# The next image's first convolution at the end of an image's program, its gate convolutions later, and set-up loads awaited in three groups

## The chip, the cores and the metric

The kernel runs on one core of one Trainium2 chip. The metric is the device time of one execution in microseconds (us); lower is better. The engines are PE (TensorE), DVE (VectorE), ACT (ScalarE), POOL (GpSimd) and SP, whose queue issues every data transfer here.

## What is computed

Eight images of 512 channels by 32 x 32 pixels go through two layers, each image by itself.

```python
x = x + _L0_conv_ref(_gn(x), ...)      # layer 0
t = _to_tokens(x)
t = t + _L1_attn_ref(_ln_t(t), ...)    # layer 1: 8-head attention over 1024 tokens
t = t + _L1_ffn_ref(_ln_t(t), ...)     # Haar low band -> 2048 hidden (GELU) -> 256
```

Inside layer 0, `xz = conv1x1(gn(x), in_w, in_b)` is split in two. The first half, through a further 1x1 convolution c1, gives f1 (256 channels x 1024), on which three levels of selective scans run; the second half is the gate z, used only near the layer's end: `out = out1 * silu(z)`.

## The kernel before, in words

A set-up block runs once, then a loop `nc.Fori(0, B)` runs one program per image. Each engine has its own instruction stream, written out by hand; they meet only through counted semaphores (`signal(...)` is one that is counted per image), and at the end of each image all engines meet at a barrier, at which SP also waits for the output's stores (`stored`), and the image's semaphores are cleared. Nothing of the next image is issued before that barrier except what the program itself puts there: `load_ahead` (L435) fetches the next image into XP, and `group_norm` with `group_means` and `group_std` (L440 to L474) normalize it into XN, which is thus finished some time before the image's end.

The set-up folds weights: `wf` (in-projection times c1, L503, copied at L564), its bias `f1_b` (L507, L567), the attention bias `o_b` (L510, L569), and `w1`, the interpolation folded into fc1 (L518, evicted by ACT at L532 and L535). All 20 loads count on one semaphore `weights_in`, and PE, ACT and DVE wait for all of them. The first image is normalized last, and it reaches SBUF through two loads issued behind the 20.

An image's program begins with `conv_in(wf, n)` for n = 0 to 3 (L630): the four 128 x 512 tiles of f1, four matmuls each, into PSUM banks 0 to 3, which ACT copies into F1 (`keep_in`, L1000). Four more tiles with `wz` (the gate) go to banks 4 to 7 and are kept in Z. Between them stand `project` (L654, the scan's inputs from F1), `keep_dt` and `keep_rows` on ACT (L1021, L1025, L1028), `spread_dt` (L658), and ACT's `steps(0)` (L1040), from which the softplus on DVE, `first_low`, and then the scans follow.

The scans are 96 units u of 16 states in 6 groups. For each 512-wide step t, PE broadcasts a row into a ring of banks 4 to 7 (`b_row`, L679), DVE multiplies it (`drive`, L1344) and scans it (`scan`, L1364), POOL weighs it (L1662), and PE adds the states up (`sum_states`, L704). PE's list in the first units also has the pieces of the 2 x 2 convolution (`conv_2x2`, L647). The order on PE is:

```python
for u in range(N_UNITS):
    while ahead < min(STEP_AT[u + 1] + 2, N_STEPS):
        b_row(ahead)
        ahead += 1
    if u >= 2:
        sum_states(u - 2)
    for piece in CONV_AFTER.get(u, ()):
        conv_2x2(*piece)
```

`b_row(t)` waits for `z_act(t + 1)` while t is under 4, since the gate's tiles share the ring's banks, and for `scanned(t - 3)` after that. An image ends with the MLP: PE's last product is fc2 (L990), DVE adds it to the image (L1606 to L1613), and SP stores it (L621).

## Time and profile before

| what | value |
|---|---|
| median of 3 runs | 6269.99 us (6260.96 to 6272.57) |
| the profiled execution | 6269.39 us, its span 6267.7 us |
| PE busy | 5485.6 us, 88% |
| DVE busy | 4428.2 us, 71% |
| POOL busy | 3158.7 us, 50% |
| ACT busy | 2531.8 us, 40% |
| mean granted TensorE clock | 0.967 |

The span runs from the first to the last instruction. The busy shares are means over stages that differ: in the attention and the MLP PE is busy nearly all the time, in the scans it is DVE. The loop starts at 93.26 us, the second image's program at 861.30 us. Matmuls of 128 x 512 in f32 appear as two records each, so that `x32` is 16 matmuls; a record of a run of them takes 0.43 us at the full clock and twice that at half.

### The profile page before, as it was taken

How to read it: one execution, taken by the hardware profiler on the slowest of the kernel's cores; microseconds unless marked ns; L12 is line 12 of the kernel's file. 1: busy time of each engine (PE TensorE's matmuls, PEld its weight loads, DVE VectorE, ACT ScalarE, POOL GpSimd, SP SyncE). 2: the span in 40 equal slices, each digit the busy share in tenths (PEclk: the TensorE clock that was granted, in tenths of full speed). 3: DMA queues.
4: the chain of work that ended last, by engine and by line, in shares of the span. 5: the costliest groups of instructions: out<-in, count | busy, mean ns of one | idle time of the engine just before them, and what ended most of it. 6: DMA issues, size and time to landing. Idle time of an engine off the chain costs nothing. (4 is left out here: it accounts for less than half of the span.)

```text
span 6267.7 us, 51912 instructions
## 1 busy us (share of the span) xinstructions
PE 5485.6 (88%) x17760; PEld 2535.7 (40%) x17760; DVE 4428.2 (71%) x5786; ACT 2531.8 (40%) x3396; POOL 3158.7 (50%) x1524
## 2 busy tenths in 40 slices
PE   6879988799888998789987899878998789977899
PEld 3333443344434344343443434334443344433444
DVE  2985659856598665976659675696656967579675
ACT  2533335333453333533345333453334534344342
POOL 0863518635285442854438443383534835358352
PEclk9999999999999999999999999999999999999999
DMA  3420024200241002410024100240003400034001
GB/s 129 145 84 0 1 89 144 74 0 6 96 142 64 1 27 84 143 54 0 27 93 147 41 0 27 104 146 30 1 27 112 155 14 1 27 123 147 11 1 41
DMA packets 101754, 401.01 MB, mean 64 GB/s; under 512 B 11464, under 2 KB 12512, under 8 KB 96864
## 3 DMA queue, kind: packets, MB, share of 16 engines
q1 hardware_dynamic: 101440, 397.20, 18.0%
q8 instruction: 151, 2.47, 0.2%
q14 instruction: 163, 1.34, 0.1%
HBM read 379.16 MB, written 17.99 MB: 63 GB/s over the span
## 5 line engine op out<-in xcount | busy, mean ns | idle before, releaser
L1662 POOL TENSOR_TENSOR arena<-arena 128x1024 f32<-128x1024 f32 x512 | 1205.3, 2359 | 1214.9 <-DVE arena L1364 1051.6
L1702 POOL TENSOR_TENSOR arena<-arena 128x1024 f32<-128x1024 f32 x448 | 1079.0, 2408 | 1153.9 <-ACT arena L1285 1098.9
L1364 DVE TENSOR_TENSOR_SCAN arena<-arena,ps 128x512 f32<-128x512 f32 x1024 | 1266.4, 1237 | 0.2
L704 PE MATMUL ps<-arena,ident 128*128 128x512 f32 x2048 | 991.0, 604 | 18.2 <-POOL arena L1662 18.2
L1097 ACT ACTIVATE arena<-arena,vecs 128x1024 f32<-128x1024 f32 x512 | 587.3, 1147 | 640.7 <-DVE arena L1364 637.5
L1285 ACT ACTIVATE arena<-ps 128x1024 f32<-128x1024 f32 x512 | 519.4, 1024 | 665.8 <-PE ps L891 648.0
L1521 DVE TENSOR_REDUCE maxima<-ps 128x1 f32<-128x1024 f32 x512 | 607.6, 1220 | 245.2 <-PE ps L868 240.7
L1344 DVE TENSOR_TENSOR ps<-arena,ps 128x512 f32<-128x512 f32 x1024 | 687.4, 672 | 34.0 <-PE ps L679 30.8
L679 PE MATMUL ps<-scans,sel 96*128 96x512 bf16 x1024 | 378.2, 400 | 362.0 <-DVE arena L1364 335.9
L889 PE MATMUL ps<-qk_parts 128*128 128x512 f32 x2048 | 621.5, 426 | 24.7 <-DVE arena L1534 14.8
L704 PEld LDWEIGHTS ps<-arena,ident 128*128 128x128 f32 x2048 | 391.2, 194 | 330.2 <-issue 266.6
L901 PE MATMUL ps<-arena 128*64 128x512 f32 x2048 | 522.5, 611 | 0.0
L889 PEld LDWEIGHTS ps<-qk_parts 128*128 128x128 f32 x2048 | 350.0, 191 | 381.3 <-issue 197.0
L1667 POOL TENSOR_TENSOR arena<-arena 128x1024 f32<-128x1024 f32 (+1 forms) x256 | 393.1, 1543 | 168.6 <-DVE arena L1370 112.1
L858 PE MATMUL ps<-arena,wqkv 128*128 128x512 f32 x1024 | 462.4, 598 | 5.5 <-ACT arena L1252 5.5
L1370 DVE TENSOR_TENSOR_SCAN arena<-arena,ps 128x64 f32<-128x64 f32 (+1 forms) x1024 | 411.9, 464 | 35.2 <-ACT arena L1100 23.7
L707 PE MATMUL ps<-arena,ident 128*128 128x128 f32 (+1 forms) x1024 | 340.1, 456 | 86.2 <-POOL arena L1667 83.8
L679 PEld LDWEIGHTS ps<-scans,sel 96*128 96x128 bf16 x1024 | 100.0, 100 | 731.3 <-DVE arena L1364 661.0
L1539 DVE RECIPROCAL arena<-ps 128x512 f32<-128x512 f32 x64 | 214.9, 3357 | 234.6 <-PE ps L909 234.6
L1509 DVE SCALAR_TENSOR_TENSOR qk_parts<-ps,vecs,qk_parts 64x1024 fp32r<-64x1024 f32 x128 | 164.3, 1284 | 285.3 <-ACT qk_parts L1267 283.2
L1267 ACT ACTIVATE qk_parts<-ps,vecs 64x1024 fp32r<-64x1024 f32 x128 | 142.0, 1109 | 487.7 <-PE ps L858 486.1
L858 PEld LDWEIGHTS ps<-arena,wqkv 128*128 128x128 f32 x1024 | 189.3, 193 | 245.9 <-issue 233.8
(169 smaller groups left out, 7448.0 us busy)
## 6 DMA issues: line engine op xcount, KB each, us to landing
arena<-c_rows SPq DMA_DIRECT2D x552, 512.0 KB, 3.6
arena<-in_x SPq DMA_DIRECT2D x34, 1024.0 KB, 8.7
arena<-in_fc SPq DMA_DIRECT2D x8, 2048.0 KB, 13.3
out<-arena SPq DMA_DIRECT2D x32, 512.0 KB, 2.8
arena<-in_proj SPq DMA_DIRECT2D x9, 1024.0 KB, 4.8
scans<-in_c SPq DMA_DIRECT2D x8, 1024.0 KB, 5.6
arena<-in_c SPq DMA_DIRECT2D x8, 1024.0 KB, 8.4
arena<-in_fc SPq DMA_DIRECT2D x1, 4096.0 KB
```

What stands on the lines that cost most here:

```text
L679: mm = pe.matmul(ring(t), sel[:, n, :], SPL[0:96, g.x_col + cs.start:g.x_col + cs.stop], start=True, stop=True)
L704: mm = pe.matmul(out, ident[:], HC[:, u % 3, BANK * k:BANK * k + BANK], start=False, stop=n == N_STATE - 1)
L858: mm = pe.matmul(ps[:, bank + j, :], wqkv[:, ct, P * h:P * h + P], TN[:, ct, cs], start=ct == 0, stop=ct == CT - 1)
L889: pe.matmul(ps[:, bank + j, :], k, q[:, cs], start=part == 0, stop=False)
L901: mm = pe.matmul(ps[64 * j:64 * j + 64, 6, :], V[:, kt, HD * h:HD * h + HD], PR[:, i % 4, cs], start=kt == 0, stop=kt == KT - 1)
L1097: nc.scalar.activation(DECAY[:, u % 2, :], DELTA[:, g.col:g.col + L1], ACT.Exp, scale=vecs[:, a:a + 1]).then_inc(decay.sem, 1)
L1285: nc.scalar.activation(PR[:, i % 4, :], double_bank(("scores", h, kt), slice(0, P)), ACT.Exp, scale=SCALE)\
L1344: nc.vector.tensor_tensor(row, DU[:, at:at + BANK], row, ALU.mult).then_inc(driven.sem, 1)
L1364: ins = nc.vector.tensor_tensor_scan(h[:, cs][:, w], DECAY[:, u % 2, cs][:, w], ring(t)[:, w], start, ALU.mult, ALU.add)
L1521: nc.vector.tensor_reduce(maxima[:, e, 2 * (qt // 4), qt % 4:qt % 4 + 1], double_bank(("smax", h, qt), slice(0, P)), AX_X, ALU.max)\
L1662: ins = nc.gpsimd.tensor_tensor(HC[:, u % 3, :], H[:, u % 3, :], CB[:, j % 3, :], ALU.mult)
L1702: nc.gpsimd.tensor_tensor(sums, PR[:, 0, :] if kt == 1 else sums, PR[:, i % 4, :], ALU.add).then_inc(den_pool.sem, 1)
```

## The change

- **End of an image.** The four f1 tiles are issued by PE right behind fc2, for the next image (`scans_conv`, waiting for the normalized image, `gn_next["dve"](20)`), and kept by ACT (`keep_scans`) behind the norm's last steps; ACT waits for them before the barrier. The image's program begins with `project`.
- **Gate tiles.** Tiles 0 to 2 are made behind the first `spread_dt`, into banks 4 to 6; tile 3 goes to bank 3, half of it in unit 0 and half in unit 1, and is kept by ACT in unit 2. `b_row(3)` no longer waits for it. The first item's delta times input (`DU_FIRST`) gets a place of its own, since XN is still read.
- **Set-up.** The first image is loaded first, then four loads on `conv_in`, two on `hidden_in` and 14 on `weights_in`. The norm, the folding of wf and its bias run first, then w1, then the attention bias, then the first image's four f1 tiles. `S_FC1` moves to another region.

```diff
@@ -254,6 +254,7 @@
+        DU_FIRST = region(37344, [L1])
@@ -292,7 +293,7 @@
-        S_FC1 = region(2560, [CT, HID])
+        S_FC1 = region(30720, [CT, HID])
@@ -307,12 +308,16 @@
+        conv_in = sem("conv_in")
+        hidden_in = sem("hidden_in")
...
+        first_pe = sem("first_pe")
+        first_act = sem("first_act")
@@ -444,6 +449,17 @@
+        def scans_conv(pe, n):
+
+            j, o = divmod(n, DT)
+            for ct in range(CT):
+                mm = pe.matmul(ps[:, n, :], wf[:, ct, P * o:P * o + P], XN[:, ct, BANK * j:BANK * j + BANK], start=ct == 0, stop=ct == CT - 1)
+            return mm
+
+        def keep_scans(n):
+            j, o = divmod(n, DT)
+            return nc.scalar.activation(F1[:, o, BANK * j:BANK * j + BANK], ps[:, n, :], ACT.Identity, bias=f1_b[:, o:o + 1])
+
@@ -475,41 +491,43 @@
-        W_ALL = 16 * 20
+        W_ALL = 16 * 14
...
+                load_ahead(sp, gn_first, t["x"][0])
+                for dst, src in [(gmat[:], t["gmat"]), (S_INW, t["in_x"]), (S_C1, t["c1"]), (vecs[:], t["vecs"])]:
+                    sp.dma_start(dst, src).then_inc(conv_in, 16)
+                for dst, src in [(S_U, t["up"]), (S_FC1, t["fc1"])]:
+                    sp.dma_start(dst, src).then_inc(hidden_in, 16)
...
-                    (S_INW, t["in_x"]), (S_C1, t["c1"]), (S_U, t["up"]), (S_FC1, t["fc1"]), (vecs[:], t["vecs"]), (ident[:], t["ident"]),
-                    (gmat[:], t["gmat"]), (S_SEL[0:96], t["sel"]), (S_NEG, t["neg"]), (mask4[:], t["mask4"]),
-                    (wz[:], t["in_z"]), (wout[:], t["out"]), (wqkv[:], t["qkv"]), (S_PROJ, t["proj"]),
-                    (xw[1][:], t["xw1"]), (xw[2][:], t["xw2"]), (xw[3][:], t["xw3"]),
-                    (dtw[1][DT_ROW:DT_ROW + R_DT, :], t["dtw1"]), (dtw[2][DT_ROW:DT_ROW + R_DT, :], t["dtw2"]),
-                    (dtw[3][DT_ROW:DT_ROW + R_DT, :], t["dtw3"]),
+                    (ident[:], t["ident"]), (S_PROJ, t["proj"]), (S_SEL[0:96], t["sel"]), (S_NEG, t["neg"]), (mask4[:], t["mask4"]),
+                    (wz[:], t["in_z"]), (xw[1][:], t["xw1"]), (dtw[1][DT_ROW:DT_ROW + R_DT, :], t["dtw1"]),
+                    (xw[2][:], t["xw2"]), (dtw[2][DT_ROW:DT_ROW + R_DT, :], t["dtw2"]),
+                    (xw[3][:], t["xw3"]), (dtw[3][DT_ROW:DT_ROW + R_DT, :], t["dtw3"]), (wout[:], t["out"]), (wqkv[:], t["qkv"]),
...
-                load_ahead(sp, gn_first, t["x"][0])
...
-                sp.wait_ge(setup_pe, SETUP_PE)
+                sp.wait_ge(setup_pe, SETUP_PE + 1)
...
-                pe.wait_ge(weights_in, W_ALL)
+                pe.wait_ge(conv_in, 64)
...
-                        pe.matmul(ps[:, 4, o:o + 1], S_C1[:, m, P * o:P * o + P], vec("in_bx", m), start=m == 0, stop=m == DT - 1)
-                for o in range(CT):
-                    for m in range(CT):
-                        mm = pe.matmul(ps[:, 4, 2 + o:3 + o], S_PROJ[:, m, P * o:P * o + P], vec("v_b", m), start=m == 0, stop=m == CT - 1)
+                        mm = pe.matmul(ps[:, 4, o:o + 1], S_C1[:, m, P * o:P * o + P], vec("in_bx", m), start=m == 0, stop=m == DT - 1)
...
-                pe.wait_ge(setup_dve, 1 + 1)
+                for k in range(2):
+                    group_means(pe, gn_first, k, 5)
+                pe.wait_ge(setup_dve, 2)
+                pe.wait_ge(hidden_in, 32)
@@ -518,24 +536,35 @@
+                pe.wait_ge(weights_in, W_ALL)
+                for o in range(CT):
+                    for m in range(CT):
+                        mm = pe.matmul(ps[:, 7, o:o + 1], S_PROJ[:, m, P * o:P * o + P], vec("v_b", m), start=m == 0, stop=m == CT - 1)
+                mm.then_inc(setup_pe, 1)
...
-                for k in range(2):
-                    group_means(pe, gn_first, k, 5)
+                pe.wait_ge(setup_act, SETUP_ACT)
+                pe.wait_ge(*gn_first["dve"](20))
+                for n in range(4):
+                    scans_conv(pe, n).then_inc(first_pe, 1)
...
-                act.wait_ge(weights_in, W_ALL)
-                act.wait_ge(consts_set, CONSTS)
+                group_std(act, gn_first, 5)
...
+                act.wait_ge(conv_in, 64)
...
-                group_std(act, gn_first, 5)
+                act.wait_ge(setup_dve, SETUP_DVE)
+                for n in range(4):
+                    act.wait_ge(first_pe, n + 1)
+                    keep_scans(n).then_inc(first_act, 1)
+                act.wait_ge(first_act, 4)
@@ -543,6 +572,12 @@
+                group_norm(dve, gn_first, 5)
+                dve.wait_ge(setup_pe, 1)
+                nc.vector.tensor_copy(wf[:], ps[:, 0:4, 0:D]).then_inc(setup_dve, 1)
+                dve.wait_ge(setup_pe, 2)
+                a = VEC["c1_b"][0]
+                nc.vector.tensor_tensor(f1_b[:], ps[:, 4, 0:2], vecs[:, a:a + 2], ALU.add).then_inc(setup_dve, 1)
@@ -560,19 +595,13 @@
-                dve.wait_ge(setup_pe, 1)
-                nc.vector.tensor_copy(wf[:], ps[:, 0:4, 0:D]).then_inc(setup_dve, 1)
-                dve.wait_ge(setup_pe, 2)
-                a = VEC["c1_b"][0]
-                nc.vector.tensor_tensor(f1_b[:], ps[:, 4, 0:2], vecs[:, a:a + 2], ALU.add).then_inc(setup_dve, 1)
+                dve.wait_ge(setup_pe, SETUP_PE + 1)
...
-                nc.vector.tensor_tensor(o_b[:], ps[:, 4, 2:6], vecs[:, a:a + 4], ALU.add).then_inc(setup_dve, 1)
+                nc.vector.tensor_tensor(o_b[:], ps[:, 7, 0:4], vecs[:, a:a + 4], ALU.add).then_inc(setup_dve, 1)
...
-                dve.wait_ge(setup_pe, SETUP_PE)
-                group_norm(dve, gn_first, 5)
@@ -624,14 +653,12 @@
-                    def conv_in(w, n):
-                        j, o = divmod(n % 4, DT)
-                        for ct in range(CT):
-                            mm = pe.matmul(ps[:, n, :], w[:, ct, P * o:P * o + P], XN[:, ct, BANK * j:BANK * j + BANK], start=ct == 0, stop=ct == CT - 1)
-                        mm.then_inc(conv_pe.sem, 1)
-
-                    for n in range(4):
-                        conv_in(wf, n)
+                    def gate_conv(n, bank, cts=range(CT)):
+                        j, o = divmod(n, DT)
+                        for ct in cts:
+                            mm = pe.matmul(ps[:, bank, :], wz[:, ct, P * o:P * o + P], XN[:, ct, BANK * j:BANK * j + BANK], start=ct == 0, stop=ct == CT - 1)
+                        if ct == CT - 1:
+                            mm.then_inc(conv_pe.sem, 1)
@@ -642,7 +669,8 @@
-                                pe.wait_ge(*conv_act(6))
+                                pe.wait_ge(*conv_act(2))
+                                pe.wait_ge(*z_act(4))
@@ -671,7 +699,8 @@
-                            pe.wait_ge(*z_act(t + 1))
+                            if t < 3:
+                                pe.wait_ge(*z_act(t + 1))
@@ -734,18 +763,15 @@
-                    conv_in(wz, 4)
...
-                        pe.wait_ge(*conv_act(2 * j + 2))
...
-                    conv_in(wz, 5)
...
-                    conv_in(wz, 6)
-                    conv_in(wz, 7)
+                    for n in range(3):
+                        gate_conv(n, RING_BANK + n)
@@ -757,10 +783,13 @@
+                        if u < 2:
+                            pe.wait_ge(*step_act(2))
+                            gate_conv(3, 3, range(2 * u, 2 * u + 2))
...
-                            pe.wait_ge(*conv_act(8))
+                            pe.wait_ge(*conv_act(4))
@@ -989,21 +1018,18 @@
+                    pe.wait_ge(*gn_next["dve"](20))
+                    for n in range(4):
+                        scans_conv(pe, n).then_inc(conv_pe.sem, 1)
...
-                    def keep_in(dst, bias, n, done):
-                        j, o = divmod(n % 4, DT)
+                    def keep_z(n, bank):
+                        j, o = divmod(n, DT)
...
-                        nc.scalar.activation(dst[:, o, BANK * j:BANK * j + BANK], ps[:, n, :], ACT.Identity, bias=bias(o)).then_inc(done.sem, 1)
-
-                    def keep_z(n):
-                        keep_in(Z, lambda o: vec("in_bz", o), n, z_act)
-
-                    for n in range(4):
-                        keep_in(F1, lambda o: f1_b[:, o:o + 1], n, conv_act)
+                        nc.scalar.activation(Z[:, o, BANK * j:BANK * j + BANK], ps[:, bank, :], ACT.Identity, bias=vec("in_bz", o)).then_inc(z_act.sem, 1)
@@ -1014,7 +1040,7 @@
-                        act.wait_ge(*conv_pe(8 + 2 * k + 2))
+                        act.wait_ge(*conv_pe(4 + 2 * k + 2))
@@ -1130,25 +1156,24 @@
-                    keep_z(4)
...
-                    keep_z(5)
...
-                    keep_z(6)
-                    keep_z(7)
+                    for n in range(3):
+                        keep_z(n, RING_BANK + n)
...
+                            keep_z(3, 3)
@@ -1298,6 +1323,10 @@
+                    for n in range(4):
+                        act.wait_ge(*conv_pe(8 + n + 1))
+                        keep_scans(n).then_inc(conv_act.sem, 1)
+                    act.wait_ge(*conv_act(8))
@@ -1318,7 +1347,7 @@
-                        delta, du = DELTA[:, ITEMS[0][2]], DU[:, ITEMS[0][2]]
+                        delta, du = DELTA[:, ITEMS[0][2]], DU_FIRST
@@ -1329,7 +1358,6 @@
-                        dve.wait_ge(*conv_pe(8))
@@ -1341,7 +1369,8 @@
-                            nc.vector.tensor_tensor(row, DU[:, at:at + BANK], row, ALU.mult).then_inc(driven.sem, 1)
+                            du = DU[:, at:at + BANK] if g.index else DU_FIRST[:, chunk(t)]
+                            nc.vector.tensor_tensor(row, du, row, ALU.mult).then_inc(driven.sem, 1)
...
```

PE's instructions at the start of an image's program, before and with the change (`arena,wf` are the f1 tiles, `arena,wz` the gate's, `arena,xw` is `project`, `scans,dtw` is `spread_dt`, `scans,sel` is `b_row`, `arena,scans` a piece of the 2 x 2 convolution):

```order
L630 MATMUL ps<-arena,wf 128x512 x16
L630 MATMUL ps<-arena,wz 128x512 x4
L654 MATMUL ps<-arena,xw 104x512 x4
L630 MATMUL ps<-arena,wz 128x512 x4
L658 MATMUL ps<-scans,dtw 128x512 x2
L630 MATMUL ps<-arena,wz 128x512 x8
L658 MATMUL ps<-scans,dtw 128x512 x2
L679 MATMUL ps<-scans,sel 128x512 x6
L647 MATMUL ps<-arena,scans 128x256 x3
```

```order
L682 MATMUL ps<-arena,xw 104x512 x4
L686 MATMUL ps<-scans,dtw 128x512 x2
L659 MATMUL ps<-arena,wz 128x512 x12
L686 MATMUL ps<-scans,dtw 128x512 x2
L708 MATMUL ps<-scans,sel 128x512 x4
L659 MATMUL ps<-arena,wz 128x512 x2
L708 MATMUL ps<-scans,sel 128x512 x2
L659 MATMUL ps<-arena,wz 128x512 x2
L675 MATMUL ps<-arena,scans 128x256 x3
```

The f1 tiles are gone from here, all gate tiles stand behind the first `spread_dt`, and the last gate tile stands in two halves between `b_row`s.

PE's instructions at the end of an image's program, with the change (L1019 is fc2, L449 and L450 are the group means of the next image):

```order
L1019 MATMUL ps<-arena 128x512 x4
L449 MATMUL ps<-small,gmat 128x2
L450 MATMUL ps<-small,gmat 128x2
L1019 MATMUL ps<-arena 128x512 x12
L456 MATMUL ps<-arena,wf 128x512 x16
L610 UNCONDITIONAL_BRANCH
L609 REGISTER_ALU
L609 COMPARE_AND_BRANCH
```

Before, the row with `arena,wf` is not there, and the branch follows fc2.

PE's set-up instructions, before and with the change (`ps<-arena 128x512 x32` and `ps<-scans,arena 128x512 x32` are w1's products, `vecs,arena 128x1 x16` the attention bias):

```order
L503 MATMUL ps<-arena 128x256 x8
L507 MATMUL ps<-vecs,arena 128x1 x4
L510 MATMUL ps<-vecs,arena 128x1 x16
L518 MATMUL ps<-arena 128x512 x32
L444 MATMUL ps<-small,gmat 128x2
L445 MATMUL ps<-small,gmat 128x2
L444 MATMUL ps<-small,gmat 128x2
L445 MATMUL ps<-small,gmat 128x2
```

```order
L521 MATMUL ps<-arena 128x256 x8
L525 MATMUL ps<-vecs,arena 128x1 x4
L449 MATMUL ps<-small,gmat 128x2
L450 MATMUL ps<-small,gmat 128x2
L449 MATMUL ps<-small,gmat 128x2
L450 MATMUL ps<-small,gmat 128x2
L536 MATMUL ps<-scans,arena 128x512 x32
L542 MATMUL ps<-vecs,arena 128x1 x16
L456 MATMUL ps<-arena,wf 128x512 x16
```

The group means moved from behind w1's products to before them, the attention bias from before to behind, and the f1 tiles of the first image were added.

## Rows read from the trace of the kernel before

**Rows 1.** Timeline of PE (start us, us, engine line op, tiles), from the first image's end
```profile
842.42 10.55 PE L990 MATMUL ps<-arena 128*128 128x512 f32 x24
864.99 15.92 PE L630 MATMUL ps<-arena,wf 128*128 128x512 f32 x32 [12.02 <-issue]
...
884.18 3.60 PE L654 MATMUL ps<-arena,xw 128*104 128x512 f32 x8
887.61 3.60 PE L630 MATMUL ps<-arena,wz 128*128 128x512 f32 x8
...
905.19 1.89 PE L679 MATMUL ps<-scans,sel 96*128 96x512 bf16 x4 [3.10 <-DVE scans L1316]
```

**Rows 2.** The same stretch: DVE's timeline, SP's, SP's waits (us, times, longest)
```profile
843.12 2.98 DVE L473 TENSOR_SCALAR arena<-arena,small 128x1024 f32<-128x1024 f32 x4 [3.77 <-ACT small L452]
```

```profile
855.64 1.47 SPq L621 DMA_DIRECT2D out<-arena  x2
861.30 0.36 SPq L584 DMA_DIRECT2D scans<-in_c  x1
```
```profile
SPq L581 <- DMA out<-arena: 2.5, 1, 2.5
```

**Rows 3.** ACT's timeline after the second image's start
```profile
887.81 0.59 ACT L1021 ACTIVATE scans<-ps 8x512 f32<-8x512 f32 x1 [1.13 <-PE ps L654]
...
889.34 1.00 ACT L1028 ACTIVATE scans<-ps 32x1024 f32<-32x1024 f32 x1
...
893.15 1.11 ACT L1040 ACTIVATE arena<-ps,vecs 128x1024 f32<-128x1024 f32 x1 [1.22 <-PE ps L658]
```

**Rows 4.** Windows of 2 us (us, PE busy, granted clock, DMA share, GB/s)
```profile
854.00:856.00 2.00, 0.00 (x0) 0.81 0.00 0
...
866.00:868.00 2.00, 2.00 (x4) 0.50 1.03 397
868.00:870.00 2.00, 2.00 (x4) 0.78 0.09 37
```

**Rows 5.** The second image's scans begin: PE's timeline, then DVE's
```profile
908.43 0.61 PE L679 MATMUL ps<-scans,sel 96*128 96x512 bf16 x1 [1.36 <-DVE arena L1364]
910.21 0.61 PE L679 MATMUL ps<-scans,sel 96*128 96x512 bf16 x1 [1.16 <-DVE arena L1364]
...
918.66 0.59 PE L679 MATMUL ps<-scans,sel 96*128 96x512 bf16 x2
```
```profile
919.07 0.70 DVE L1344 TENSOR_TENSOR ps<-arena,ps 128x512 f32<-128x512 f32 x1 [0.26 <-PE ps L679]
```

**Rows 6.** PE's timeline in the set-up
```profile
36.80 6.70 PE L503 MATMUL ps<-arena 128*128 128x256 f32 x16 [36.80 <-DMA dtw<-in_dtw]
...
44.15 5.03 PE L510 MATMUL ps<-vecs,arena 128*128 128x1 f32 x32
49.43 15.81 PE L518 MATMUL ps<-arena 128*128 128x512 f32 x32 [0.25 <-DVE f_b L567]
65.92 14.00 PE L518 MATMUL ps<-arena 128*128 128x512 f32 x32 [0.69 <-ACT w L532]
86.45 0.56 PE L444 MATMUL ps<-small,gmat 128*128 128x2 f32 x2 [6.53 <-DVE small L461]
```

**Rows 7.** DVE's timeline in the set-up, then SP's first row of the loop
```profile
43.54 1.23 DVE L564 COPY wf<-ps 128x1024 f32<-128x1024 f32 x1 [3.08 <-PE ps L503]
...
81.01 4.84 DVE L458 BATCH_NORM_STATS2 small<-arena 128x6 f32<-128x512 f32 x8
...
89.65 2.98 DVE L473 TENSOR_SCALAR arena<-arena,small 128x1024 f32<-128x1024 f32 x4 [1.55 <-ACT small L452]
```
```profile
93.26 0.35 SPq L584 DMA_DIRECT2D scans<-in_c  x1
```

**Rows 8.** DMA issues of the page (KB each, us to landing)
```profile
arena<-in_x SPq DMA_DIRECT2D x34, 1024.0 KB, 8.7
```

**Rows 9.** PE's timeline at the last image's end
```profile
6249.05 10.55 PE L990 MATMUL ps<-arena 128*128 128x512 f32 x24
```

## The prediction

> **What bounds the kernel now.** I first read the page's busy shares: PE 88%, DVE 71%. They are means over stages, so I then read the timelines of each engine where the change works: around the end of the first image and in the set-up. The reader should see three things there.
>
> First, the boundary between two images. PE ends fc2 at 842.42 + 10.55 = 852.97 and then stands idle until 864.99 [rows 1]. In between DVE and SP finish the output: the last store is issued by 857.11, SP waits 2.5 us for it (859.6), and SP starts the next image at 861.30, 1.7 us later [rows 2]. PE follows SP by 3.7 us. The next image's normalized input was ready at 846.10 [rows 2], so the f1 tiles could have run in that gap.
>
> Second, the start of an image is one chain. PE makes f1 and a gate tile, projects from 884.18 [rows 1]; ACT keeps the projection until 890.34 and then needs PE's `spread_dt`, which stands behind a second gate tile, so that `steps(0)` starts at 893.15, 28.2 us after PE's restart [rows 3]. The softplus follows, and the first `b_row` is at 905.19 [rows 1]. From there DVE is the busy engine, and in the first units PE keeps up only just: it idles 1.36 and 1.16 us before two rows and is then behind, since DVE waits 0.26 us for a row of 918.66 [rows 5].
>
> Third, the set-up: PE starts at 36.80, when the last of all loads has landed, works to 79.92, and only then DVE starts on the first image, whose norm ends at 92.63 [rows 6, 7].
>
> **Term 1, the end of an image.** Added on PE: 16 matmuls of 128 x 512, 32 records. They follow fc2 without a pause, so at fc2's pace (24 records in 10.55 us, some 0.43 us a record less the overlap of the last) they take 13.7 us, until 866.7. The last copy on ACT, 0.7 us as an estimate from the 0.59 us of a copy of as many columns on fewer partitions [rows 3], ends at 867.5. The barrier now waits for this instead of for the store at 859.6. With the same 1.7 us behind it SP restarts at 869.2, 7.9 us later than before, and PE 3.7 us behind it at 872.9. DVE's final additions and the stores are covered by the f1 tiles now. Without the f1 tiles they would be the end again.
>
> **Term 2, the start of an image.** Removed ahead of `steps(0)`: the f1 tiles, gate tile 0, and gate tile 1 between projection and `spread_dt`. What stays: `project`, 8 records. The clock is the question. It was 0.81 in the window from 854 us, when PE had just stopped, 0.50 while PE ran from 866, and 0.78 in the window from 868 us: half speed until about 868.9, 3.9 us after the restart [rows 4]. The f1 tiles used to pay for that (15.92 us for what takes 13.7). Now `project` pays: 4.5 records at 0.86 us, 3.5 at 0.43, together 5.4 us against 3.4. So it ends at 878.3, `keep_dt` at 879.0 (0.1 us of delay, 0.6 of work), ACT's two further copies 1.9 us later (888.40 to 890.34, rows 3) at 880.9, and `steps(0)` starts at 881.0. `spread_dt` is done by then, at about 880.0. That is 12.1 us before 893.15.
>
> The Trainium skill speaks against this move on the page TensorE: Matmul & The Clock Gate, section HAM oscillation: short groups of matmuls with waits between them let the engine fall back to half rate every time, and long groups keep it fast. By that rule the sum of this term would be that of the slower rival below. The trace agrees that the fall happens (0.50 after the idle stretch), not yet that it would happen within the new order.
>
> **Term 3, the three gate tiles behind `spread_dt`.** From `steps(0)` to the first `b_row` there are 12.0 us of softplus on ACT and DVE (893.15 to 905.19). Three tiles (24 records, 10.3 us) and the second `spread_dt` (4 records, 1.7 us) start 1.0 us before `steps(0)` and end 1 us before the row is wanted. Cost nothing; this cover is thin, and at half clock it is gone. On ACT the third copy of a gate tile comes ahead of the first decay and the second item's steps, both of which had time to spare: the first scan is at +14 us.
>
> **Term 4, the last gate tile between `b_row`s.** 8 records, 3.4 us at full clock. They find 1.36 + 1.16 = 2.5 us of idle PE, so PE is 0.9 us later from there on, and since the row at 918.66 was already late by 0.26, DVE waits that much longer. Nothing on DVE gives it back: the scans follow each other. The ends of this term are 0 (PE, busier than before, may get its full clock sooner, where a lone row took 0.61 us, rows 5) and 4.4 us (all at half: 6.9 less 2.5). I take 0.9, since the rows before are near to it.
>
> So each of the seven boundaries changes by -12.1 + 0.9 = -11.2 us, together **-78.4 us**.
>
> **Term 5, set-up and first image.** A 1 MB load of the image takes 8.7 us to land [rows 8]; with two, issued first, about 11 us, and the small weights a little behind, an estimate of 12. PE then needs 36.80 to 44.15 = 7.4 us for wf and its bias (19.4); the group means to the norm's end take 86.45 to 92.63 = 6.2 us (25.6), DVE's statistics (4.84 us) being covered by wf; the copy of wf and the bias 1.5 us (27.1) [rows 6, 7]. w1's products take 49.43 to 79.92 = 30.5 us (57.6), the attention bias 5.0 (62.6), the f1 tiles 15.9 because they start at half clock as w1's did (78.5), ACT's last copy 0.8, the start of the loop 0.6 (92.63 to 93.26): 79.9. PE is idle only 1.4 us here, so `project` runs at full clock, and `steps(0)` is at 79.9 + 3.4 + 0.7 + 1.9 + 0.1 = 86.0. Before it was at 93.3 + 28.2 = 121.5. With term 4: -35.5 + 0.9 = **-34.6 us**. The loads that are now last (wqkv, wout) are hidden behind w1. The moved buffer S_FC1, the added semaphores and `DU_FIRST` change no duration; I cost them at nothing.
>
> **Term 6, the last image** also makes f1 tiles, for nobody. fc2 ends at 6249.05 + 10.55 = 6259.60 [rows 9]; with 13.7 + 0.8 us, and 1.5 us more to the end of the span as before (6267.7, where the last store landed 6.6 us after fc2 as in the first image, at 6266.2), the span ends at 6275.6: **+7.9 us**.
>
> The sum is -78.4 - 34.6 + 7.9 = -105.1 us. The profiled execution took 6269.39 us (0.6 under the median of the runs), so I expect **6164 us**. About 0.2%, 13 us, is what a measurement here can tell from no change.
>
> **The rivals.**
>
> *The last gate tile at half clock.* The lone rows at 908.43 and 910.21 take 0.61 us, and PE was idle before the first row: so it could be that both halves run at 0.86 us a record. Then term 4 is 4.4 us in each image, 8 x 3.5 = 28 us more: 6192 us. Against it: the gate tiles now keep PE busy until just before the first row.
>
> *PE stays at half clock from the restart through the gate tiles, and the kernel is slower.* From 872.9: project 6.9 us, keep_dt 0.7, `spread_dt` 3.4, three gate tiles 20.6, `spread_dt` 3.4, so the first row is at 907.9, 2.7 us later than before; with 4.4 for the last gate tile each later image loses 7.1 us, 50 us in all. The first image gains only 133.5 - 114.9 - 4.4 = 14.2 us, and the last f1 tiles cost 7.9: 6269 + 50 - 14 + 8 = 6313 us. It decides as soon as each later image loses more than (34.6 - 7.9) / 7 = 3.8 us. For it speaks that `project` now ends in a wait for ACT 5.4 us after a cold start. Against it, that the wait is 0.7 us and more than 10 us of matmuls follow.
>
> *PE's restart takes longer.* It comes 3.7 us after SP's, while 2 MB of weights for the 2 x 2 convolutions move (share 1.03 until about 868.2) [rows 4]. If PE got its next instructions only when they are through, 3.3 us later, the seven boundaries would lose 23 us: 6187 us. The Trainium skill, page Runtime: NRT & Kernel Launch, section Instruction fetch mechanics, says that a taken branch to a target outside the window must fetch its page before going on. That fits a restart behind SP; no row shows the fetch itself.
>
> **How the numbers follow.** My forecast gets 0.71, the half-clock gate tile 0.20, the longer restart 0.04, the slower rival 0.04, and 0.01 is left for something that eats it all. For the low end term 4 is 0 (-7), the set-up 4 us shorter, and the restarts 5 us shorter together: 6148. The high end takes in the gate tile at half clock and 3 us of set-up: 6195. Faster 0.95, within 0.2% 0.01, slower 0.04.
>
> **What would show it.** In the changed profile: PE's f1 tiles directly behind fc2, some 13.7 us; the second image's SP start 16.3 us after fc2's end instead of 8.3; `steps(0)` 8.1 us after PE's restart; PE's third gate tile and `spread_dt` done before DVE's `first_low`; DVE's waits for `b_row` in the first units of about 1 us in all; the loop starting near 80 us. An image's period should be about 761 us instead of 772. It is wrong if `project` or the gate tiles run at 0.86 us a record throughout, or if DVE's waits for rows exceed 3 us an image.

## The result, and the profile after

The changed kernel takes 6162.69 us (median of 4 runs, 6160.24 to 6165.19) against 6269.50 us for the kernel before: ratio 0.9832, 95% interval 0.9815 to 0.9849, so 106.8 us less. The profiled execution took 6162.12 us, its span is 6160.4 us and its mean granted clock 0.974 (before 0.967). The forecast was 6164 us.

**The boundary between two images.** PE's timeline of the changed kernel, from the first image's last fc2 products into the second image's first units (start us, us, engine line operation, output <- inputs, in brackets the idle time before it and what ended it; L456 are the f1 tiles, L682 `project`, L686 `spread_dt`, L659 the gate tiles, L708 `b_row`):

```profile
805.70 10.55 PE L1019 MATMUL ps<-arena 128*128 128x512 f32 x24
816.09 13.90 PE L456 MATMUL ps<-arena,wf 128*128 128x512 f32 x32
835.95 6.63 PE L682 MATMUL ps<-arena,xw 128*104 128x512 f32 x8 [5.96 <-issue]
842.51 1.98 PE L686 MATMUL ps<-scans,dtw 8*128 8x512 f32 x4
844.42 10.57 PE L659 MATMUL ps<-arena,wz 128*128 128x512 f32 x24
854.92 1.98 PE L686 MATMUL ps<-scans,dtw 8*128 8x512 f32 x4
857.05 1.04 PE L708 MATMUL ps<-scans,sel 96*128 96x512 bf16 x4 [0.16 <-DVE scans L1345]
857.93 1.88 PE L659 MATMUL ps<-arena,wz 128*128 128x512 f32 x4
860.08 0.39 PE L708 MATMUL ps<-scans,sel 96*128 96x512 bf16 x1 [0.27 <-DVE arena L1393]
861.85 0.39 PE L708 MATMUL ps<-scans,sel 96*128 96x512 bf16 x1 [1.38 <-DVE arena L1393]
```

This answers to [rows 1, 5]. The f1 tiles stand directly behind fc2 and fill what was idle time; PE is idle 5.96 us at the restart where it was 12.02. Between `project` and the rows PE does not pause, and the first row waits 0.16 us where it waited 3.10. The lone rows take 0.39 us, not 0.61, in this image.

The same stretch on ACT, SP and DVE, for [rows 2, 3]; the third fence holds SP's waits (us in total, times, longest):

```profile
830.02 0.69 ACT L461 ACTIVATE arena<-ps,f_b 128x512 f32<-128x512 f32 x1 [2.75 <-PE ps L456]
...
845.05 1.09 ACT L1066 ACTIVATE arena<-ps,vecs 128x1024 f32<-128x1024 f32 x1
```
```profile
832.43 0.36 SPq L613 DMA_DIRECT2D scans<-in_c  x1
```
```profile
SPq L610 <- PEq L610: 8.1, 1, 8.1
SPq L610 <- DMA out<-arena: 2.4, 1, 2.4
```
```profile
870.72 0.69 DVE L1373 TENSOR_TENSOR ps<-scans,ps 128x512 f32<-128x512 f32 x1 [0.26 <-PE ps L708]
```

ACT's last copy ends at 830.71, and SP restarts 1.7 us later. SP still waits 2.4 us for the stores, and then 8.1 us for the other engines: the f1 tiles are the end of the image now. `steps(0)` starts 9.1 us after PE's restart here, where it took 28.2 us.

The granted clock there, in windows of 2 us (us, then busy us and count of PE, PE's weight loads, DVE, ACT and POOL, granted clock, DMA share, GB/s), for [rows 4]:

```profile
834.00:836.00 2.00, 0.06 (x1) 0.06 (x1) 0.00 (x0) 0.33 (x1) 0.00 (x0) 0.77 0.82 336
836.00:838.00 2.00, 2.00 (x3) 0.89 (x4) 0.00 (x0) 0.96 (x1) 0.00 (x0) 0.50 1.02 426
...
840.00:842.00 2.00, 2.00 (x4) 0.59 (x2) 0.00 (x0) 0.31 (x1) 0.00 (x0) 0.52 0.06 25
842.00:844.00 2.00, 2.00 (x6) 0.66 (x4) 0.00 (x0) 1.36 (x2) 0.00 (x0) 1.00 0.00 0
```

`project` alone runs at the lower level (1.2 GHz, clock 0.50); from 842 us on it is 2.4 GHz again, before the gate tiles.

In the third to the eighth image the clock falls once more, for about 3 us, where the first rows and the first half of the last gate tile stand. PE's timeline in the fifth image, whose `steps(0)` is at 3126.71 us, and one window there:

```profile
3140.06 3.10 PE L659 MATMUL ps<-arena,wz 128*128 128x512 f32 x4
```
```profile
3140.00:3142.00 2.00, 2.00 (x4) 0.91 (x3) 1.97 (x3) 1.75 (x2) 0.00 (x0) 0.50 0.00 0
```

These four records take 3.10 us, not the 1.88 of the second image. DVE doesn't feel it: its waits for PE in these units are 0.74 us in each of the eight images.

**The set-up.** PE's timeline, for [rows 6]; then DVE's first work on the image and ACT's `steps(0)`:

```profile
12.69 5.29 PE L521 MATMUL ps<-arena 128*128 128x256 f32 x16 [12.69 <-DMA vecs<-in_vecs]
...
25.25 16.12 PE L536 MATMUL ps<-scans,arena 128*128 128x512 f32 x32 [4.79 <-DVE f_b L580]
42.06 14.00 PE L536 MATMUL ps<-scans,arena 128*128 128x512 f32 x32 [0.69 <-ACT w L556]
55.90 3.63 PE L542 MATMUL ps<-vecs,arena 128*128 128x1 f32 x32
59.39 15.68 PE L456 MATMUL ps<-arena,wf 128*128 128x512 f32 x32
76.39 3.65 PE L682 MATMUL ps<-arena,xw 128*104 128x512 f32 x8 [1.33 <-PEq L497]
```
```profile
10.31 4.85 DVE L474 BATCH_NORM_STATS2 small<-arena 128x6 f32<-128x512 f32 x8 [8.88 <-DMA arena<-in_x]
```
```profile
82.52 1.09 ACT L1066 ACTIVATE arena<-ps,vecs 128x1024 f32<-128x1024 f32 x1
```

**Where the time went**, from the starts of SP's loads, `steps(0)` and the end of fc2 in all eight images of both traces:

| stretch | before | after | change | forecast |
|---|---|---|---|---|
| start to the first `steps(0)` | 121.59 | 82.52 | -39.1 | -35.5 |
| fc2's end to the next `steps(0)`, mean of 7 | 40.3 | 27.4 | 7 x -12.93 = -90.5 | 7 x -12.1 = -84.7 |
| `steps(0)` to fc2's end, mean of 8 | 731.96 | 733.74 | 8 x 1.8 = +14.3 | 8 x 0.9 = +7.2 |
| last fc2's end to the span's end | 8.13 | 16.07 | +7.9 | +7.9 |
| sum | | | -107.3 | -105.1 |

The third line is the one that needs an explanation: +1.8 us is near the forecast's +0.9 in size, but DVE's wait in the first units did not grow. The same 0.26 us stands there as in [rows 5], and DVE's waits for PE in these units are 0.7 us in all (1.0 before). So the images lost time elsewhere. DVE's 256 scans of an image serve as marks. Means of all eight images, from the traces:

| stretch of an image | before | after | change |
|---|---|---|---|
| `steps(0)` to the 128th scan | 244.36 | 243.82 | -0.54 |
| 128th to the 150th scan (the start of the fifth group) | 22.13 | 22.97 | +0.84 |
| 150th to the last scan | 55.88 | 55.87 | 0.0 |
| last scan to the out convolution (the last norm) | 10.52 | 11.61 | +1.09 |
| out convolution to fc2's end | 399.07 | 399.46 | +0.39 |

The stretch with the last gate tile became shorter, not longer: 243.8 us in each image, where it was 244.1 to 245.3. From `steps(0)` to the out convolution it is 334.3 us on the mean where it was 332.9, with six of the images at 334.8 to 335.2. Two places carry the loss. First, PE's timeline at the start of the fifth group in the fifth image, of the kernel before and of the changed one:

```profile
3466.39 2.07 PE L707 MATMUL ps<-arena,ident 128*128 128x512 f32 x2 [4.81 <-POOL arena L1667]
3468.25 1.82 PE L701 MATMUL ps<-arena,diag 128*128 128x512 f32 x2
3469.91 1.02 PE L707 MATMUL ps<-arena,ident 128*128 128x512 f32 x2
```
```profile
3382.27 2.07 PE L736 MATMUL ps<-arena,ident 128*128 128x512 f32 x2 [4.86 <-POOL arena L1696]
3384.14 1.91 PE L730 MATMUL ps<-arena,diag 128*128 128x512 f32 x2
3385.85 1.91 PE L736 MATMUL ps<-arena,ident 128*128 128x512 f32 x2
3387.56 0.63 PE L711 MATMUL ps<-scans,sel 96*128 96x512 bf16 x1
```

Behind the same wait for POOL the products run at half clock in both, but in the changed kernel for about 1.3 us longer (a third pair at 1.91 us instead of 1.02). A half-clock stretch of about 7 us stands at this place in seven images of the changed kernel and in two of before; the others have about 3 us. Then the end of the scans, the last norm and the out convolution, before and after:

```profile
3532.14 0.71 PE L707 MATMUL ps<-arena,ident 128*128 128x128 f32 x4 [0.97 <-POOL arena L1667]
...
3535.00 0.49 PE L724 MATMUL ps<-scans,cm_same 128*128 128x128 f32 x2 [0.37 <-ACT scans L1115]
...
3542.75 9.90 PE L801 MATMUL ps<-arena,wout 128*128 128x512 f32 x16 [5.41 <-DVE arena L1450]
```
```profile
3449.28 2.99 PE L736 MATMUL ps<-arena,ident 128*128 128x128 f32 x12 [0.97 <-POOL arena L1696]
3452.64 0.79 PE L753 MATMUL ps<-scans,cm_same 128*128 128x128 f32 x2 [0.37 <-ACT scans L1141]
...
3461.82 9.58 PE L830 MATMUL ps<-arena,wout 128*128 128x512 f32 x16 [5.41 <-DVE arena L1479]
```

Compare the first pair of the last norm: 0.49 us before, 0.79 us after, for the same product. Windows of the changed kernel show the fall:

```profile
3448.00:3450.00 2.00, 1.02 (x7) 0.68 (x6) 2.00 (x13) 0.59 (x2) 1.32 (x2) 0.93 0.00 0
3450.00:3452.00 2.00, 1.95 (x9) 1.79 (x8) 1.90 (x4) 0.12 (x1) 1.00 (x2) 0.50 0.00 0
```

In the kernel before the clock was 1.00 up to 3540 us, behind the last norm, and fell in the wait before the out convolution (9.90 us there). In the changed kernel it falls 12 us ahead of that convolution and slows the norm as well. It falls ahead of the norm in six of the eight images, and in two of before. In the changed kernel the last scan to the out convolution takes 12.1 us in those six and 10.2 us in the other two. Nothing of this code was changed; only where the falls come is different.

### The profile page after: what moved, and what is told of

The parts are those of the page before. It is cut to its first block and busy times, and to the rows that moved or that the text cites. A ratio compares the mean times of both kernels' runs of the same rounds, so it can differ in the third digit from the quotient of the medians.

```text
span 6160.4 us, 51990 instructions
## 1 busy us (share of the span) xinstructions
PE 5492.5 (89%) x17792; PEld 2535.4 (41%) x17792; DVE 4428.3 (72%) x5786; ACT 2533.9 (41%) x3400; POOL 3159.0 (51%) x1524
## 5 line engine op out<-in xcount | busy, mean ns | idle before, releaser
L1550 DVE TENSOR_REDUCE maxima<-ps 128x1 f32<-128x1024 f32 x512 | 607.5, 1220 | 245.3 <-PE ps L897 240.7
L708 PE MATMUL ps<-scans,sel 96*128 96x512 bf16 x1024 | 368.5, 389 | 327.6 <-DVE arena L1393 324.3
L1373 DVE TENSOR_TENSOR ps<-arena,ps 128x512 f32<-128x512 f32 x768 | 516.2, 672 | 18.3 <-PE ps L708 16.8
L1399 DVE TENSOR_TENSOR_SCAN arena<-arena,ps 128x64 f32<-128x64 f32 (+1 forms) x1024 | 411.9, 464 | 34.5 <-ACT arena L1126 23.7
L708 PEld LDWEIGHTS ps<-scans,sel 96*128 96x128 bf16 x1024 | 98.5, 99 | 693.3 <-DVE arena L1393 651.5
```

The costliest lines, as they stand in the source:

```text
L708: mm = pe.matmul(ring(t), sel[:, n, :], SPL[0:96, g.x_col + cs.start:g.x_col + cs.stop], start=True, stop=True)
L1373: nc.vector.tensor_tensor(row, du, row, ALU.mult).then_inc(driven.sem, 1)
L1550: nc.vector.tensor_reduce(maxima[:, e, 2 * (qt // 4), qt % 4:qt % 4 + 1], double_bank(("smax", h, qt), slice(0, P)), AX_X, ALU.max)\
```

## The experiments

The kernel before was run in the same sessions: medians 6269.3 to 6271.3 us. Ratios are against it. Differences from the change (6162.69 us) are between sessions, over which the kernel before moved by 2 us. The mark "SP" is the first load of an image's program.

### The set-up alone

The set-up of the change in front of the image loop of before (f1 tiles at the start of the program, gate tiles in their old places).

```diff
-                for n in range(4):
-                    scans_conv(pe, n).then_inc(first_pe, 1)
```

> The changed set-up (image first, loads on three semaphores, norm first) with the loop of the kernel before, f1 tiles and gates in their old places. Theory of the sum: the set-up is worth what the loop's start moves, some 33 us (59.4 us, where the changed kernel's f1 tiles start, plus 0.9, against 93.3), so about 6237 us. Rival: the set-up gains only together with the moved f1 tiles (clock, waits), then less than 25 us, above 6245 us. A third view: PE's half-clock stretches inside an image fall differently when the start moves, up to 2.7 us an image either way, 6215 to 6258 us.

Measured: 6237.73 us (6237.31 to 6238.57), ratio 0.9950 (0.9934 to 0.9967), 33.6 us less than before. The loop starts at 61.78 us instead of 93.26, which is 31.5 us. The earlier loads and the norm and folding done first are nearly a third of the whole gain, and they come once.

### Only the f1 tiles and the set-up

The changed kernel with the gate tiles back in their old places: tile 0 ahead of `project`, tile 1 behind it, 2 and 3 behind the first `spread_dt`.

```diff
+                    gate_conv(0, RING_BANK)
                     for j in range(2):
                         mm = project(1, j, 0, BANK, F1[:, :, BANK * j:BANK * j + BANK])
...
+                    gate_conv(1, RING_BANK + 1)
...
-                    for n in range(3):
-                        gate_conv(n, RING_BANK + n)
+                    gate_conv(2, RING_BANK + 2)
+                    gate_conv(3, RING_BANK + 3)
...
-                            gate_conv(3, 3, range(2 * u, 2 * u + 2))
```

> The changed kernel with the gate tiles back in their old places: tile 0 ahead of the projection, tile 1 ahead of spread_dt, 2 and 3 behind it, none between b_rows. Theory of the sum: tile 0 puts 3.4 us and tile 1 puts 2.7 us back on the path of each of 8 images, 49 us, and the last tile's price (0 to 0.9 us each) goes: 6205 to 6212 us. Rival: moving the gate tiles was worth nothing since the softplus hides them either way: 6163 us.

Measured: 6208.60 us (6199.90 to 6212.62), ratio 0.9899 (0.9882 to 0.9915). Tile 0 pays for the cold start now:

```profile
841.38 5.58 PE L659 MATMUL ps<-arena,wz 128*128 128x512 f32 x8 [6.09 <-issue]
```

`steps(0)` comes 17.2 to 19.5 us after SP, and 10.9 to 12.6 us in the changed kernel. So the f1 tiles' move is worth 29.1 us beyond the set-up (6237.73 to 6208.60), and the gate tiles' move 45.9 us more (6208.60 to 6162.69). Of the seven boundaries' gain the larger part is the gate tiles', added in this order: fc2's end to the next `steps(0)` is 40.0 us on the mean with the set-up alone, 34.5 with the f1 tiles moved and 27.4 with both. The gate tiles moved alone were not run.

### All four gate tiles ahead of the rows

```diff
-                    for n in range(3):
+                    for n in range(4):
                         gate_conv(n, RING_BANK + n)
...
-                            gate_conv(3, 3, range(2 * u, 2 * u + 2))
```

> The changed kernel with the fourth gate tile beside the other three, ahead of the first b_row, in bank 7. Theory: PE idles only 0.16 us before the first b_row, so 3.4 us more come on the path, 3.3 us an image, less nothing behind: 6163 + 26 = 6189 us. Rival: the tile costs as much between the rows (0.9 us or more) and the rest is hidden: 6163 to 6175 us.

Measured: 6176.33 us (6174.62 to 6182.80), ratio 0.9854 (0.9837 to 0.9870): 13.6 us slower than the change. PE's timeline in the second image, whose `steps(0)` is at 847.4 us:

```profile
846.79 14.00 PE L659 MATMUL ps<-arena,wz 128*128 128x512 f32 x32
...
862.63 1.04 PE L707 MATMUL ps<-scans,sel 96*128 96x512 bf16 x4
865.66 0.61 PE L707 MATMUL ps<-scans,sel 96*128 96x512 bf16 x1 [1.99 <-DVE arena L1388]
```

The first row comes 15.20 us after `steps(0)` in each image, and 12.00 in the changed kernel: the fourth tile is 3.2 us too long for the softplus that hides the other three. That would be 8 x 3.2 = 26 us. `steps(0)` to fc2's end is only 735.1 us on the mean, 1.4 us over the changed kernel's 733.7: over half of the 3.2 us comes back later in the image. The marks show where. To the 128th scan it is 247.4 us, 3.6 us more than in the changed kernel, so that the empty place between the rows gives nothing back. From the 128th to the 150th scan it is 22.2 us (23.0), and from the last scan to the out convolution 10.5 (11.6): it comes back at the two places with the half-clock stretches. PE's idle time before the second row is back (1.99 us), and so is its 0.61 us.

### The last gate tile's work twice

Each half of the last tile is issued once more, into a bank that is free there.

```diff
+                            for ct in range(2 * u, 2 * u + 2):
+                                pe.matmul(ps[:, 2, :], wz[:, ct, P:2 * P], XN[:, ct, BANK:2 * BANK], start=True, stop=True)
                             gate_conv(3, 3, range(2 * u, 2 * u + 2))
```

> The changed kernel with four more matmuls of 128x512 between the b_rows of units 0 and 1 (the last gate tile's work doubled, into bank 2, which is overwritten later). If PE had room there only for what it idles (0.27 and 1.38 us before two rows), 1.8 us of 3.4 come on DVE's path: 6163 + 14 = 6177 us. If the forecast's term of 0.9 us for the first tile was right, all 3.4 us come on top: 6190 us. If PE has room for both: 6163 us.

Measured: 6182.59 us (6175.94 to 6184.21), ratio 0.9863 (0.9846 to 0.9879): 19.9 us slower than the change, 2.5 us an image for 3.4 us of added products. DVE's timeline, at the row that shows 0.26 us in the changed kernel:

```profile
872.17 0.70 DVE L1375 TENSOR_TENSOR ps<-scans,ps 128x512 f32<-128x512 f32 x1 [1.59 <-PE ps L708]
```

DVE's waits for PE in the first units are 2.3 us in five images and 3.7 in three, instead of 0.7. The scans are 1.7 and 3.1 us later from there on. The three are those in which the clock is at its lower level for the first records of the tile. The prediction's picture of term 4 is right in kind: PE's room between the rows is limited and what goes over it lands on DVE. At the full clock one tile and about half of a second one fit.

### Where the images lost time: PE kept busy in two of its waits

Three kernels, and the same in the kernel before. At the fifth group PE waits 4.86 us for POOL: there five products of 128 x 512 are added. In front of the out convolution it waits 5.41 us for DVE: there three. They write to a free bank, and their values are not used.

```diff
+                            if u == 4 * N_STATE and k == 0:
+                                pe.wait_ge(*step_act(16))
+                                for _ in range(5):
+                                    pe.matmul(ps[:, 3, :], ident[:], FALL[:, 0:BANK], start=True, stop=True)
                             pe.wait_ge(*weighed(u + 1))
...
                     variance(N_NORMS - 1)
+                    for _ in range(3):
+                        pe.matmul(ps[:, 7, :], ident[:], FALL[:, 0:BANK], start=True, stop=True)
```

The fifth group alone:

> The changed kernel with five more matmuls of 128x512 (4.3 us at full clock) into an unused bank while PE waits some 4.8 us for POOL at the start of the fifth group. Theory: most of what images 3 to 7 lose between steps(0) and the output convolution (335.1 us in the changed kernel against 332.1 to 334.2 before) is PE at half clock behind that wait and later; kept busy, PE runs the six products behind it at full clock, 2 to 2.9 us less an image, so 6163 - 20 = 6143 us. Rival: the loss is the gate tile among the first b_rows and POOL or DVE are the bound there: no gain, 6163 us, or a loss if the added work holds PE up.

Measured: 6140.25 us (6135.12 to 6144.49), ratio 0.9795 (0.9778 to 0.9811), 22.4 us less than the change. PE's timeline there:

```profile
3368.90 4.45 PE L734 MATMUL ps<-arena,ident 128*128 128x512 f32 x10
3373.99 1.13 PE L740 MATMUL ps<-arena,ident 128*128 128x512 f32 x2 [0.63 <-POOL arena L1700]
```

The product behind the wait takes 1.13 us, not 2.07, and the granted clock is 1.00 in all windows from 3368 to 3378 us. From the 128th to the 150th scan it is 20.4 us in this kernel (23.0). `steps(0)` to the out convolution is 330.3 to 332.6 us in all eight images (334.3 on the mean in the changed kernel).

The out convolution alone:

> The changed kernel with three more matmuls of 128x512 (5.1 us at half clock) into an unused bank in PE's wait of 5.4 us ahead of the output convolution. Theory: the convolution's first half runs 9.6 us for 16 records, 6.9 at full clock, and is waited for by DVE; busy, PE gets its clock sooner, some 2 us less an image: 6163 - 16 = 6147 us. Rival: DVE's additions set the pace there and the clock comes too late: 6160 to 6166 us.

Measured: 6143.45 us (6137.14 to 6145.36), ratio 0.9798 (0.9782 to 0.9814), 19.2 us less than the change.

```profile
3447.22 2.74 PE L826 MATMUL ps<-arena,ident 128*128 128x512 f32 x6
3452.80 7.13 PE L832 MATMUL ps<-arena,wout 128*128 128x512 f32 x16 [2.83 <-DVE arena L1481]
```

The out convolution's first 16 records take 7.13 us (9.58 in the changed kernel), and from it to fc2's end it is 396.5 us in five images (399.0) and 397.6 in one. Two images give it back, with 401.3 and 402.6 us.

Both:

> Both additions in the changed kernel. Theory: the gains add up, 6163 - 36 = 6127 us. Rival (the phase of the clock moves what one gains to the other place): 6140 to 6163 us.

Measured: 6140.67 us (6130.09 to 6146.38), ratio 0.9799 (0.9783 to 0.9815). The two gains of some 20 us don't add; together they are no better than the first. The trace of the profiled execution (6130.09 us, the fastest of the four) shows what becomes of them. The fifth group keeps its gain (20.3 us from the 128th to the 150th scan). But the clock now falls 12 us ahead of the out convolution in six of eight images, and the last norm takes 12.1 us there, as in the changed kernel.

Both in the kernel before:

> Both additions in the kernel before. If half-clock stretches in the middle of an image cost both kernels, this gains too: 1.8 us at the fifth group and 2 at the output convolution, 8 images, 6270 - 28 = 6242 us. If they cost only the changed kernel, 6270 us stays.

Measured: 6247.44 us (6243.21 to 6263.86), ratio 0.9970 (0.9959 to 0.9982), 21.9 us less than before. So the half-clock stretches are no fault that the change brought in. They cost the kernel before about as much.

### Three places

In the last units the clock fell behind short products of 128 x 128 (window from 3450 us above). One more product in each of two units there, on top of both.

```diff
+                        if u in (N_UNITS - 3, N_UNITS - 1):
+                            pe.wait_ge(*rstd_act(2 * N_NORMS - 2))
+                            pe.matmul(ps[:, 3, :], ident[:], FALL[:, 0:BANK], start=True, stop=True)
                         if u >= 2:
                             sum_states(u - 2)
```

> Both additions and, as a third place, one more matmul of 128x512 (0.86 us) ahead of two of the last units' sums, where PE has only short products and waits of 0.97 us for POOL. In the run with the fifth group kept busy, half of the images still lose 1.9 us there (330.3 against 332.2 us from steps(0) to the output convolution). Theory: the clock now lasts through the last norm in every image, 1 to 2 us less an image than with both additions: 6125 us. Rival: the added matmuls cost PE more than they keep, or the clock falls anyway: 6140 us or more.

Measured: 6130.42 us (6130.32 to 6136.55, 5 runs), ratio 0.9777 (0.9764 to 0.9790): the fastest of all, 32.3 us less than the change. `steps(0)` to the out convolution is 330.2 to 330.7 us in all eight images, the only kernel where it no longer varies. The kernel with two places was run again beside it:

> The kernel with both additions once more, for a tighter comparison with the third place: 6130 to 6146 us as the runs before gave it.

Measured: 6133.90 us (6128.72 to 6146.15, 5 runs), ratio 0.9786 (0.9772 to 0.9799). The third place is no clear gain in the time: the intervals overlap. The last scan to the out convolution is now 10.2 us in every image, but from there to fc2's end it is 399.4 us on the mean, where the two runs with two places had 397.8 and 398.9: what the norm gains is lost behind it.

### The f1 tiles behind DVE's final additions

```diff
                     pe.wait_ge(*gn_next["dve"](20))
+                    pe.wait_ge(*fin_dve(12))
                     for n in range(4):
                         scans_conv(pe, n)
```

> The changed kernel with the next image's f1 tiles issued only when DVE's last addition to the image is done, 3.6 us after fc2's end, so that they no longer run beside it. Theory: the f1 tiles are the chain that ends an image, so all 3.6 us come on top in each of 8 images, 6163 + 29 = 6192 us. If the clock falls in the pause, 2 us more an image, up to 6208. Rival: the stores or the barrier set the end and the tiles have room: 6163 us.

Measured: 6206.91 us (6201.87 to 6210.56), ratio 0.9900 (0.9885 to 0.9915), 44.2 us more than the change.

```profile
821.71 16.88 PE L456 MATMUL ps<-arena,wf 128*128 128x512 f32 x32 [3.79 <-DVE arena L1643]
```

A wait of 3.79 us costs more than itself: the tiles take 16.88 us instead of 13.90. fc2's end to SP is 20.1 to 23.1 us instead of 16.1, 5.7 us more on the mean of eight, 45.5 us in all. The two lowest, 20.1 us, are the images in which the clock does not fall in the wait; there only the wait itself is added. This is the f1 tiles as the chain that ends the image, shown by moving nothing else.

## Why the prediction was right, and where it was not

**What bounds the kernel.** Right. The chain at an image's start and the idle end before it are where nearly all of the gain outside the set-up came from.

**Term 1** was right to 0.2 us: f1 tiles directly behind fc2 in 13.90 us (forecast 13.7), SP 16.1 us behind fc2's end (16.3). The late tiles show that they set it.

**Term 2** was right in mechanism and 0.8 us an image too small, 6 us in all. `project` took 6.63 us in the second image and 5.05 to 5.48 in the other six (5.4). PE restarted 3.2 to 3.6 us behind SP (3.7), and `steps(0)` followed PE's restart by 7.5 to 8.0 us, 9.1 in the second image (8.1). The kernel with the gate tiles put back shows that it is the order of PE's queue that counts: 17.2 to 19.5 us from SP instead of 10.9 to 12.6.

**Term 3** was right: no cost. The cover is even thinner than the forecast 1 us, a wait of 0.16 us at the first row, and one tile more is 3.2 us over it.

**Term 4 failed in its reason.** The step was "PE is 0.9 us later from there on, and since the row at 918.66 was already late by 0.26, DVE waits that much longer". DVE waits the same 0.26 us, and the stretch to the 128th scan is 0.5 us shorter on the mean. So the measured cost is at the term's low end, 0, or below. The reason given for that end, PE at its full clock sooner, holds for the first two images only (rows of 0.39 us). In the other six the rows and half of the tile ran at the lower level, and DVE waited no longer. PE had more room there than the idle time of [rows 5] showed: 3.4 us of work fit in 2.5 us of idle time, and with the doubled tile half of another 3.4 us in five of the images. The images did become 1.8 us longer, but from half-clock stretches at the fifth group and the last norm, which the prediction did not look for. That this is near the forecast's 0.9 us is chance.

**Term 5** was mis-sized by 3.6 us. The small weights were there at 12.69 us (forecast 12), but the wf products ran in 5.29 us where [rows 6] have 6.70. In both traces their records start 0.43 us apart at first and 0.22 us apart later; the change comes 3.1 us behind the first one, and 5.7 us in the kernel before. That is the spacing of half and of full clock, so the full clock came sooner; why it did was not followed up. The norm ended at 24.0 us (25.6), so that w1's products started at 25.25 us (27.1). The attention bias took 3.63 us, forecast 5.03. The row that I took that from stands in a stretch of the kernel before in which the granted clock fell to 0.57 between 46 and 48 us; in the changed kernel it runs at 1.00. The first image's way from SP to `steps(0)` was right (6.2 us, forecast 6.1).

**Term 6** was right: +7.9 us, as forecast.

So the 1.3 us between forecast and result are no measure of how well each step was known: the set-up and the boundaries gained 9.4 us more than forecast, and the images gave back 7.1 us of it.

**The rivals.** The gate tile at half clock did occur, for the first of its two halves, in six of the eight images (3.1 to 3.3 us for four records, 1.88 in the others). But its price of 3.5 us an image did not: DVE's waits are 0.74 us either way. The prediction had the condition partly right and the wait wrong. PE at half clock through the three gate tiles did not occur; the clock was back by 842 us, with `project`, and ahead of `steps(0)` in the other images too. The restart did not wait for the weights' loads: PE works from 835.95 us on, while the DMA share is 1.02. The Trainium skill, page TensorE: Matmul & The Clock Gate, section HAM oscillation, says that groups of matmuls with waits between them start cold each time. By that rule the new order was at risk at its restart; the trace agrees for `project`, and it agrees again at two places that the prediction had not asked about, the waits of 4.86 and 5.41 us inside an image.

**What stays open.** Some images have 401.3 to 402.6 us from the out convolution to fc2's end, where others have 399.0 or 396.5 (one image of the changed kernel, two of the kernel with the products ahead of the out convolution). All three have one more half-clock stretch, of about 7 us, that begins 395.8 to 397.8 us behind `steps(0)`; what sets it there was not followed up. The traces show for every image where the clock falls. What decides whether it falls at a given place is not shown: the same code keeps its clock in one image and loses it in the next. That is also why it stays open whether the gains of the two places could be made to add.

## What to carry to other kernels

Idle time of an engine at the end of a loop pass is the place for the first work of the next pass, as far as its input is ready; the loop's barrier then waits for that engine, and the price is what goes beyond the old end. Work that only has to be done sometime goes behind the first step of the chain at the start, as much as the next wait covers and no more: here three tiles cost nothing, and a fourth put the scans 3.2 us later. When work is moved, read TensorE's granted clock over the whole pass, not just where the edit is: here the same unchanged code came out up to 4 us longer in one image than in another of the same execution.

## What the runs showed of the hardware

- TensorE fell to its lower level in waits of 4.8 to 5.4 us or as they ended, and the work behind them was slower for 3.5 to 6 us (pairs of 128 x 512 at 1.82 to 2.07 us instead of 1.02). Eight products whose results nobody reads, in two waits, made the kernel 22.0 to 28.8 us faster.
- It also fell without such a wait. The 32 products of one column (L542) are recorded as busy all through, and the clock falls just behind them, with the f1 tiles running (0.57 in the window from 60 us). Windows of the changed kernel:

```profile
56.00:58.00 2.00, 2.00 (x21) 2.00 (x19) 0.00 (x0) 0.77 (x2) 0.00 (x0) 1.00 0.00 0
58.00:60.00 2.00, 2.00 (x16) 1.76 (x16) 0.28 (x2) 0.00 (x0) 0.00 (x0) 1.00 0.00 0
60.00:62.00 2.00, 2.00 (x4) 0.77 (x3) 0.00 (x0) 0.00 (x0) 0.00 (x0) 0.57 0.00 0
```

- These falls come at different places in images that run the same code, and with them whole images differ by up to 4 us (730.8 to 734.8 us from `steps(0)` to fc2's end in the changed kernel, 731.3 to 733.5 before).
- Half the clock costs nothing where another engine sets the pace and the work still fits: the first rows and half of a gate tile ran at 0.50 in six images, and all eight reached their 128th scan 243.8 us behind `steps(0)`.
